# Layer 1's causal attention: value products of the preceding key group behind the third score of a group instead of the fourth

## What was changed

In the causal attention the products with the values of the preceding key group are issued behind the score of index 2 (the third) and no longer behind index 3 (the fourth). Layer 0's attention (not causal) keeps index 1. The place at which ScalarE copies out a finished half (OUT_AT) stays.

```diff
-            PV_AT = G - 1 if causal else 1
+            PV_AT = 2 if causal else 1
             OUT_AT = G - 1 if causal else 2
```

## What the kernel has to compute

```python
logits = jnp.einsum('bqhd,bkhd->bhqk', q, k)
causal_mask = jnp.triu(jnp.ones((s, s), bool), 1)
logits = jnp.where(causal_mask, -jnp.inf, logits) * scale
att = jax.nn.softmax(logits, axis=-1)
out = jnp.einsum('bhqk,bkhd->bqhd', att, v).reshape(b, s, d)
```

## The kernel as it stood

| | us |
|---|---|
| median of 3 runs | 1839.29 |
| lowest and highest | 1837.18, 1839.97 |
| profiled execution, its own time | 1833.47 |
| its span in the profile | 1831.6 |
| TensorE busy over the span | 1513.0 (83%) |
| VectorE busy | 1196.9 (65%) |
| ScalarE busy | 977.4 (53%) |
| GpSimd busy | 533.5 (29%) |

### Profiler output for the unedited kernel

One profiled execution on the slowest core, in us unless ns is written; L12 is line 12 of the kernel. 1 busy time (PEld: TensorE's weight loads), 2 busy tenths in 40 slices (PEclk: granted clock), 3 DMA queues, 4 the chain that ended last, 5 costly groups with the idle time before them and its releaser, 6 DMA issues. The chain is left out here.

```text
span 1831.6 us, 27871 instructions
## 1 busy us (share of the span) xinstructions
PE 1513.0 (83%) x8907; PEld 824.4 (45%) x8908; DVE 1196.9 (65%) x4538; ACT 977.4 (53%) x2014; POOL 533.5 (29%) x466
## 2 busy tenths in 40 slices
PE   5858999999985688888888779999987982389997
PEld 3512222222223466666665543333346761146665
DVE  6978877777715999999985167777615668311111
ACT  2835776677774566666666336666654551111121
POOL 1782000000001455556646452121211332331111
PEclk9968999999997899999999889999999995689999
DMA  7195223343000000000004535456120122621110
GB/s 218 58 232 73 32 34 100 43 93 47 1 27 1 1 1 1 1 1 2 1 2 96 106 127 71 65 102 89 43 92 1 18 41 41 221 95 40 49 42 6
DMA packets 116040, 106.02 MB, mean 58 GB/s; under 512 B 45811, under 2 KB 92987, under 8 KB 115902
## 3 DMA queue, kind: packets, MB, share of 16 engines
q1 hardware_dynamic: 110641, 93.83, 24.3%
q0 software_dynamic: 2640, 6.31, 0.9%
q10 hardware_dynamic: 2624, 4.19, 0.7%
HBM read 68.56 MB, written 36.41 MB: 57 GB/s over the span
## 5 line engine op out<-in xcount | busy, mean ns | idle before, releaser
L1119 DVE TENSOR_REDUCE arena<-banks 128x2 f32<-128x1024 f32 (+1 forms) x448 | 484.2, 1108 | 169.7 <-PE banks L935 114.9
L1040 ACT ACTIVATE arena<-banks 128x512 f32<-128x512 f32 (+3 forms) x896 | 444.5, 556 | 199.1 <-PE banks L974 192.8
L935 PE MATMUL banks<-arena 96*128 96x512 bf16 (+3 forms) x896 | 269.8, 377 | 42.4 <-DVE arena L1119 21.8
L974 PE MATMUL banks<-arena 98*128 98x512 bf16 (+3 forms) x896 | 273.1, 363 | 7.8 <-ACT arena L1040 7.8
L988 PE MATMUL banks<-arena 128*32 128x512 f32 (+3 forms) x1792 | 219.7, 562 | 13.1 <-ACT arena L1040 10.0
L2049 DVE MATCH_REPLACE8 arena<-arena 128x77 f32<-128x77 f32 x1024 | 213.9, 224 | 0.0
L935 PEld LDWEIGHTS banks<-arena 96*128 96x128 bf16 x896 | 77.5, 100 | 217.2 <-DVE arena L1119 128.6
L974 PEld LDWEIGHTS banks<-arena 98*128 98x128 bf16 x896 | 82.8, 98 | 180.1 <-ACT arena L1040 115.8
L2907 DVE COPY arena<-banks 128x1024 f32<-128x1024 f32 x23 | 28.2, 1225 | 197.2 <-PE banks L2841 197.2
L2041 DVE MAX8 arena<-arena 128x8 f32<-128x77 f32 x1024 | 149.6, 224 | 0.7
L1911 POOL TENSOR_SCALAR arena<-arena 128x256 f32<-128x256 f32 x32 | 17.8, 556 | 421.7 <-DVE arena L2029 421.7
(11 more groups left out here) (302 smaller groups left out, 2500.1 us busy)
## 6 DMA issues: line engine op xcount, KB each, us to landing
arena<-parts SPq DMA_DIRECT2D x192, 128.0 KB, 7.0
arena<-in_L_ffn_W SPq DMA_DIRECT2D x12, 1024.0 KB, 10.9
v<-arena SPq DMA_DIRECT2D x32, 256.0 KB, 3.4
arena<-v SPq DMA_DIRECT2D x16, 512.0 KB, 10.6
parts<-arena SPq DMA_DIRECT2D x12, 512.0 KB, 5.2
parts<-arena SPq DMA_DIRECT2D x16, 384.0 KB, 2.5
arena<-in_L_ffn_W ACTq DMA_DIRECT2D x4, 1024.0 KB, 9.5
arena<-sorted_rows SPq DMA_DIRECT2D x23, 129.0 KB, 2.2
```

What stands on the lines that cost most here:

```text
L935: mm = pe.matmul(bank[:, 0:w], qst[r][0:KS, j, i * P:(i + 1) * P], kst[r][0:KS, j, kb * BANK:kb * BANK + w], start=True, stop=not diag)
L974: pe.matmul(bank, kst[r][0:KM, j, kt * P:(kt + 1) * P], qst[r][0:KM, j, half * BANK + lo:(half + 1) * BANK], start=True, stop=True).then_i ...
L1040: act.activation(prob[:, gi % 2 * G + j, lo:BANK], PS[:, 4 + n % 3, 0:BANK - lo], ACT.Exp, scale=SCALE).then_inc(sem(s + "_exp"), 1)
L1119: dve.tensor_reduce(m2[u % 2][:, 2 * pair:2 * pair + 2, i, kb], PS[:, 2 * (n % 2):2 * (n % 2) + 2, 0:w], AX.X, ALU.max).then_inc(sem(s + " ...
```

## On the chip

New time over old: 1.0105, so slower.

| | before | after |
|---|---|---|
| median, us | 1838.45 (4 runs) | 1857.73 (4 runs) |
| lowest to highest | 1837.18 to 1839.97 | 1857.44 to 1858.71 |
| span of the profiled execution | 1831.6 | 1856.1 |

The ratio is 1.0105 (95% interval 1.0088 to 1.0123): slower by 1.05%, about 19.3 us, outside the forecast range. The spans differ by more, 24.5 us, since the profiled execution of the kernel before, at 1833.47 us, was 5 us faster than its median. From the first mask to the last the kernel before takes 252.5 us and the kernel after 273.8 us (1098.8 to 1372.6): these 21.3 us hold the loss, and the rest of the spans' difference lies outside the stage that the change touches.

What follows compares the result with a forecast made beforehand. The prediction took TensorE as the bound where the change acts. It set 3.5 us lost against 2.5 us gained, about +1 us, and forecast 1840.0 us, between 1831 and 1848.

Steps and rivals of the forecast that it cites:

- That TensorE bounds the stage and only its waits can change: Where the change acts, TensorE is busy 94.23 of 100 us; no instruction is added or removed, so only its waits change.
- the cost is the mask: Before the value products, GpSimd's mask of the preceding group loses its slack and may be waited for: 3.5 us lost.
- it sits in the narrow groups: In narrow groups the mask comes close: one ends at 1172.55, with the third score issued near 1172.4.
- two groups a unit wait 0.1 to 0.3 us, 2 to 5 us in all: Two narrow groups in each of eight units wait 0.1 to 0.3 us each for the mask, 2 to 5 us, an estimate.
- About one exponential, 0.60 us, of slack goes: Behind the fourth score, the preceding group's 0.64 us mask had about one exponential (0.60 us) more to finish; that goes.
- the place is otherwise nearly symmetric, with 1 to 4 us gained: Products fill the gap before the fourth score, no longer that before the next group's first score: 1 to 4 us back.
- The way to the faster side: If masks finish in time, 96 groups save 0.13 us each, 12 us, giving 1830 us; faster by over 0.2%: chance 0.25.

## Afterwards

### Why the prediction was wrong

The main cause, outright: TensorE's fixed order now reaches the value products of a masked key group before GpSimd's mask of that group is done, so TensorE waits; and since the fourth score of the next group stands behind these products, the next mask is late as well. In the profiled execution 56 weight loads of the products waited 32.2 us for GpSimd's mask and 40 matmuls 17.7 us, where 2 and 1 had waited 1.6 and 0.5 us. The kernel went from 1838.45 to 1857.73 us, a ratio of 1.0105. With the masks left out it took 1831.45 us (the kernel before in the same comparison: 1836.46), and with the products moved only where the preceding group is unmasked 1831.52 us; moved only where it is masked it took 1858.47 us. A mask shortened by 0.23 us brought the changed kernel to 1847.19 us (the kernel before in that comparison: 1838.12).

- **That TensorE bounds the stage and only its waits can change: right.** Busy time of PE was 1513.0 us and is 1517.5; its busy share from 1200 to 1300 us fell from 94.23 to 89.47 us in 100.
- **That the cost is the mask: right. That it sits in the narrow groups: only in part.** In one unit of the trace after, PE waited 0.37 us for the mask of a group of 512 queries, 0.41 and 0.42 us for two groups of 384, and 0.47 us each for two groups of 256: 2.14 us in all, and wide groups have their part.
- **That two groups a unit wait 0.1 to 0.3 us, 2 to 5 us in all: wrong, and this is the step that failed.** Five or six groups a unit wait (five show it at the matmul, and a mask 0.23 us shorter took six times that, 1.37 us, off a unit), 0.44 us on average (17.7 us in 40 waits). The estimate set the new place of the products against the mask's time in the old trace, 1171.91 us, as if the mask stayed there. It does not: the mask follows the fourth score's exponential, and that score now waits for the products to be streamed. In two neighbouring groups of 384 and 256 queries the chain from products to products is 0.79 us (products until the score), 0.32 (score until its exponential), 0.45 (exponential until the mask) and 0.70 (mask until the products): 2.26 us. It was 1.98 us before, 1.71 us in the new order without masks, and 2.02 us with the mask shortened.
- **"About one exponential, 0.60 us, of slack goes": too small.** The fourth score, and with it the mask, now also comes later by the time of the products ahead of it: 0.79 us in the two groups above, 0.99 us at full width (1170.50 to 1171.49 in the trace after). Only the next group's three scores and the fills between them can now cover exponential and mask.
- **That the place is otherwise nearly symmetric, with 1 to 4 us gained: of about the right size.** Where no mask is in the way the third place is better: by 4.9 us with the products moved only behind the 32 unmasked groups, and by 3.0 us between two kernels without masks, one in each order, which is little over the noise. In the kernel with 4.9 us gained, the fills' weight loads waited 31.2 us for VectorE's reductions between 1080 and 1390 us, against 40.3 before. That fits a better spacing of the fills, but no run isolates it.
- **The way to the faster side, each of 96 places saving 0.13 us: it had the sign of the unmasked places, and not of the masked ones.** The 32 unmasked places at that price make 4.2 us, near the 4.9 measured, but no run shows that the saving is the gap that was priced.

The Trainium skill's "Perfetto Trace Analysis", section "Optimization Strategy", advises to find the gaps on the engine that counts and the instruction that ends them. The trace agrees with it after the change (0.42 and 0.47 us before the products, both ended by the mask). A gap that does not exist yet has to be found by following the instruction that the move pushes back.

**What stays open.** At 1.86 us a unit, eight units lose 14.9 us; the trace after lost 21.3 us between the first mask and the last. Five units lost 9.3 us, and the rest of the attention behind them, from the first mask behind the unmasked groups of the sixth unit to the last mask, lost 11.3. Its windows show another granted clock. First the kernel before, then after, then the kernel with the products behind the third score only where the preceding group is masked (length, busy us of PE, PEld, DVE, ACT and POOL, granted clock, DMA share, GB/s):

```profile
1296.00:1353.00 57.00, 50.26 (x358) 17.05 (x354) 20.49 (x33) 42.40 (x102) 12.84 (x21) 0.97 0.01 1
```

```profile
1306.00:1373.00 67.00, 55.80 (x351) 17.55 (x349) 20.10 (x32) 42.83 (x100) 12.92 (x21) 0.87 0.00 1
```

```profile
1311.00:1372.00 61.00, 50.32 (x352) 16.70 (x350) 20.15 (x32) 42.69 (x100) 12.66 (x20) 0.97 0.00 1
```

The third kernel waits for the mask nearly as long (15.2 us at the matmuls against 17.7) and has the clock of before; its end from the same mask takes 68.8 us, 5.3 less than the changed kernel's 74.1. So about 5 us of the loss in this trace may be the lower clock, an estimate from one trace of each. It was not isolated, and the median of the third kernel is no lower than that of the changed one (1858.47 against 1857.73 us).

### What to carry to other kernels

Before a consumer (here the value products) is moved forward in an engine's fixed order, follow the instruction that the move pushes back, here the fourth score, to whatever it releases. If that chain comes back to the same consumer of the next turn, it is a loop, and its steps add up however busy the engines look: slack read from the old trace no longer holds. Where only some turns carry the long step (here the mask), give them their own place; with the products behind the third score after unmasked groups and behind the fourth after masked ones this kernel took 1831.52 us, 0.31% less than before (1836.46).

### What the runs showed of the hardware

- GpSimd's select took 638 ns for 128x512 float32 and 408 ns for 128x256: 0.23 us for half the elements, so some 0.18 us of it would not shrink (an estimate from these two sizes, if the time is a straight line between them). Two in a row, the second waiting for the first, start 0.71 us apart:

```profile
1167.96 0.64 POOL L1071 TENSOR_SCALAR_AFFINE_SELECT arena<-arena 128x512 f32<-128x512 f32 x1 [1.50 <-ACT arena L1040]
1168.67 0.64 POOL L1074 TENSOR_SCALAR_AFFINE_SELECT arena<-arena 128x512 f32<-128x512 f32 x1
```

  The rows are the timeline of the kernel that masks twice with the products behind the fourth score. The Trainium skill's "Perfetto Trace Analysis", section "GPSIMD Engine Instruction", advises to time this engine by the spacing of starts and not by reported spans. Here the two differ by 0.07 us, with a wait between them.
- The granted clock at the end of the attention differed, 0.87 against 0.97, between two kernels of the same work with nearly the same waits. The lower level, 1.2 GHz, shows in the rows of the changed kernel below, where the granted clock is 0.50: the eight product matmuls of 256 queries took 1.08 us, against 0.64 us at 1175.38, and stand behind a wait of 0.48 us for the mask, the last of several such waits. The Trainium skill's "TensorE: Matmul & The Clock Gate", section "What's actually happening", says that the gate sets the rate by how busy the engine has been recently. These traces bear it out only in part: the kernel before was busier (50.26 of 57 us) than the changed one (55.80 of 67 us) and had the higher clock, but the kernel with the products moved only behind masked groups was no busier (50.32 of 61 us) and had the higher clock too.

```profile
1348.89 1.08 PE L988 MATMUL banks<-arena 128*32 128x256 f32 x8 [0.48 <-POOL arena L1071]
```

```profile
1348.80:1350.00 1.20, 1.11 (x10) 0.31 (x11) 0.00 (x0) 0.00 (x0) 0.64 (x2) 0.50 0.00 0
```
